# A graph layer's edge sums: fourteen dense tiles to a batch instead of ten, at column offsets taken from the data, with 36 tiles gathered ahead of the first period

## The edit

The number of dense tiles in a period goes from 10 to 14 (a period has 50 tiles, 36 of them gathered or raw, as before), so there are 32 periods instead of 36. The first 36 tiles of all are gathered in six chunks ahead of the first period; the parting of the table and the first 14 block builds, which stood ahead of the gathers' sums, are spread over their ticks. The last 25 tiles are gathered behind the last period. At most 64 tiles are raw, where 71 were. The blocks of a batch no longer have 12 columns each at fixed places: they share 128 columns at offsets read from the data into registers of ScalarE, each block written over the tail of the one before, in a buffer of stride 136 that is set to zero once. The four lanes of the last node tiles are assigned by a small schedule.

```diff
-DN = 10
+DN = 14
 DWIN = 12
-DCOL = DN * DWIN
+DCOL = 128
+STRIDE = 136
 CH = 6
 NCH = 6
+NPRE = 6
+RAWS = 71
...
-    NP = ET // PER
-    REST = ET - NP * PER
-    NS = NP * NCH + 1
+    PRE = NPRE * CH
+    NP = (ET - PRE) // PER
+    REST = ET - PRE - NP * PER
+    NM = NPRE + NP * NCH
+    NS = NM + -(-REST // CH)
     ND = NP * DN
-    NRAW = 2 * NP - 1
+    NRAW = min(RAWS, 2 * NP)
...
-    build_tick = {}
+    build_tick = {b: (PRE - 1) * b // DN for b in range(DN)}
     for b in range(DN, NBUILD):
         half, j = b // DN - 1, b % DN
-        build_tick[b] = HALF * half + (1 + int(1.7 * j) if half < 2 * NP - 2 else j)
+        build_tick[b] = PRE + HALF * half + 1 + int(1.2 * j)
...
+    convert_at = {(PRE - 1) * b // NB: b for b in range(NB)}
...
-        blocks = sb("blocks", [P, HI * DCOL])
+        blocks = sb("blocks", [P, HI * STRIDE])
...
+            pool.wait_ge(m_r, NB)
+            nc.gpsimd.memset(blocks[:, 0:HI * STRIDE // 2], 0.0).then_inc(a_zero, 1)
             pool.wait_ge(flag_set, 1)
...
-                last = nc.tensor.matmul(psD, A[:, int(h), hi - HIS[h][0], :], parts[:, hi, 0:3 * D + 1],
+                last = nc.tensor.matmul(psD, A[:, int(h), hi - HIS[h][0], 0:DCOL], parts[:, hi, 0:3 * D + 1],
...
-                for b in range(DN):
-                    build(b)
                 for p in range(TICKS_ALL):
...
+            def columns_of(batch):
+                return nc.values_load_multi_w_load_instructions(
+                    off_i[0:1, batch * DN:(batch + 1) * DN], engines=[mybir.EngineType.Activation],
+                    min_val=0, max_val=STRIDE - DWIN, skip_runtime_bounds_check_because="the flag says that they are in range")[1]
+
-            def take_block(b):
+            def take_block(b, at):
...
-                nc.scalar.copy(A[:, h, 0:2 * n, j * DWIN:(j + 1) * DWIN].rearrange("p (b i) c -> p b i c", b=2),
+                elif j == 0:
+                    act.wait_ge(a_zero, h + 1)
+                nc.scalar.copy(A[:, h, 0:2 * n, ds(at, DWIN)].rearrange("p (b i) c -> p b i c", b=2),
                                psA[:, :, 0:n * DWIN].rearrange("p b (i c) -> p b i c", c=DWIN)).then_inc(taken, 1)
...
                     if p in build_at:
-                        take_block(build_at[p])
+                        batch, h, j = build_of(build_at[p])
+                        if h == 0 and j == 0:
+                            columns = columns_of(batch)
+                        take_block(build_at[p], columns[j])
...
-                for b in range(NB):
-                    if b < DN:
-                        ready_block(b)
-                    rest_of(b)
-                    if b and covered(b) < b:
-                        low_part(b - 1)
-                    if b + 1 == NB or covered(b + 1) > b:
-                        low_part(b)
+                part_sources()
+                find_places()
                 dve.wait_ge(x_src_in, 16 * NRAW)
...
+                    if p == PRE - 1:
+                        nc.vector.memset(blocks[:, HI * STRIDE // 2:HI * STRIDE], 0.0).then_inc(a_zero, 1)
                     if p + 1 in build_at:
                         ready_block(build_at[p + 1])
+                    if p in convert_at:
+                        b = convert_at[p]
+                        rest_of(b)
+                        if b and covered(b) < b:
+                            low_part(b - 1)
+                        if b + 1 == NB or covered(b + 1) > b:
+                            low_part(b)
...
+            def find_places():
+                nc.vector.tensor_scalar(past, off_b, iota_p[:, 0:1], None, ALU.is_le).then_inc(pos_made, 1)
+                nc.vector.tensor_scalar(off_b[:, :, 0], off_b[:, :, DN - 1], float(DWIN), iota_p[:, 0:1],
+                                        ALU.add, ALU.is_le).then_inc(pos_made, 1)
...
+            def part_sources():
+                nc.vector.tensor_scalar(idx_dense, idx_dense, P - 1, None, ALU.bitwise_and).then_inc(low_made, 1)
+                dve.wait_ge(low_made, 1)
+                nc.vector.tensor_copy(low_dense, idx_dense).then_inc(low_made, 1)
```

More of the change, by code:

```diff
@@ L53, in gnn_kernel, with chunk_period, begins, raw_of @@
     HIS = ((0, HI), (HI, NT))
-    END = NP * TICKS + REST
-    assert D == P and NT % BATCH == 0 and NB % 2 == 0 and 0 < REST <= CH and TAIL and EB * P >= ET
+    END = PRE + NP * TICKS + REST
+    assert D == P and NT % BATCH == 0 and NB % 2 == 0 and 0 < REST and TAIL and EB * P >= ET
     assert all((b - a) % 2 == 0 and (b - a) // 2 * DWIN <= 512 for a, b in HIS)
     def chunk_first(s):
-        return s // NCH * PER + DN + s % NCH * CH if s < NP * NCH else NP * PER
-    def chunk_tiles(s):
-        return CH if s < NP * NCH else REST
-    def is_raw(s, k):
-        return s < NP * NCH - 1 and s % (NCH // 2) == NCH // 2 - 1 and k == CH - 1
+        if s < NPRE:
+            return s * CH
+        if s < NM:
+            return PRE + (s - NPRE) // NCH * PER + DN + (s - NPRE) % NCH * CH
+        return PRE + NP * PER + (s - NM) * CH
+    def chunk_tiles(s):
+        return min(CH, ET - chunk_first(s))
+    def chunk_period(s):
+        return max(s - NPRE, 0) // NCH
+    def begins(r):
+        return PRE + TICKS * r
+    def raw_of(s, k):
+        g, last = divmod(s - NPRE, NCH // 2)
+        return g if last == NCH // 2 - 1 and k == CH - 1 and 0 <= g < NRAW else None
+    def raw_tile(g):
+        return PRE + g // 2 * PER + DN + CH * (NCH // 2) * (g % 2 + 1) - 1
     fills, filled = {}, {}
@@ L85, in settled @@
         return t
-    done = [settled(r * PER) for r in range(NP)]
+    done = [0] + [settled(PRE + r * PER) for r in range(1, NP + 1)]
     origin = [t * P for t in done]
     added, order = {}, 1
[L92 to L97, removed]
+    for s in range(NS):
+        order += 1
+        added["chunk", s] = order
+        if s >= NPRE and (s - NPRE) % NCH == NCH - 1 and s < NM:
@@ L98, in gnn_kernel @@
             order += 1
[L99 to L102, removed]
+            added["dense", chunk_period(s)] = order
             order += 2
-    start, lane, turn = [0] * NT, [t % 2 for t in range(NT)], [t // 2 + 1 for t in range(NT)]
+    start, lane, turn = [0] * NT, [t % 2 for t in range(NT)], [0] * NT
     for r in range(NP - 1):
         fresh = range(done[r], done[r + 1])
+        assert len(fresh) <= 4, (r, len(fresh))
@@ L109, in gnn_kernel @@
         for i, t in enumerate(fresh):
[L110 to L114, removed]
-    TICKS_ALL = start[NT - 1] + 16
+            start[t] = begins(r + 1) + 5 + i * (9 if len(fresh) > 2 else 14)
@@ new lines, in gnn_kernel @@
+    T_LAST = begins(NP)
+    free = [start[t] + 15 for t in range(done[NP - 1] - 2, done[NP - 1])]
+    free = dict(zip((done[NP - 1] % 2, 1 - done[NP - 1] % 2), free)) | {2: T_LAST, 3: T_LAST}
+    after = {}
+    for t in range(done[NP - 1], NT):
+        after[t] = T_LAST + 5
+        if t >= done[NP]:
+            s = next((s for s in range(NM, NS) if settled(chunk_first(s) + chunk_tiles(s)) > t), NS - 1)
+            after[t] = max(after[t], min(T_LAST + CH * (s + 1 - NM), END) - 1)
+        lane[t] = min(free, key=lambda q: (max(free[q], after[t]), -q))
+        start[t] = max(free[lane[t]], after[t], start[t - 1] + 2)
+        free[lane[t]] = start[t] + 15
@@ L117, in nodes_at @@
+    TICKS_ALL = start[NT - 1] + 16
+    before = [None] * NT
+    for t in range(NT):
+        turn[t] = lane[:t + 1].count(lane[t])
+        before[t] = max((i for i in range(t) if lane[i] == lane[t]), default=None)
+        assert before[t] is None or start[t] >= start[before[t]] + 15
+        assert t == 0 or start[t] > start[t - 1]
     def nodes_at(p):
@@ L120, in sums_after @@
     def sums_after(t):
-        if t < NT - 4:
-            r = next(r for r in range(NP) if done[r + 1] > t)
+        r = next((r for r in range(NP) if done[r + 1] > t), NP)
+        if r < NP:
             return added["dense", r], r % 2, origin[r]
-        s = {NT - 4: NCH * (NP - 1) + 3, NT - 3: NCH * (NP - 1) + 3, NT - 2: NS - 2, NT - 1: NS - 1}[t]
-        assert t == NT - 1 or settled(chunk_first(s) + CH) > t
-        return max(added["dense", NP - 1], added["chunk", s]), (NP - 1) % 2, origin[NP - 1]
+        s = next((s for s in range(NM, NS) if settled(chunk_first(s) + chunk_tiles(s)) > t), NS - 1)
+        return added["chunk", s], NP % 2, origin[NP]
     def build_of(b):
@@ L132, in gnn_kernel @@
     NBUILD = 2 * DN * NP
-    build_tick = {}
+    build_tick = {b: (PRE - 1) * b // DN for b in range(DN)}
     for b in range(DN, NBUILD):
         half, j = b // DN - 1, b % DN
-        build_tick[b] = HALF * half + (1 + int(1.7 * j) if half < 2 * NP - 2 else j)
+        build_tick[b] = PRE + HALF * half + 1 + int(1.2 * j)
     build_at = {p: b for b, p in build_tick.items()}
     def applies_at(p):
[L140 to L147, removed]
+        r, o = (p - PRE) // TICKS, (p - PRE) % TICKS
+        if 0 <= r < NP and 2 <= o < HALF:
+            i, n = o - 2, HALF - 2
```

(138 more changed lines are left out.)

107 lines of the change are left out of this document (55 added, 52 removed).

## What the kernel has to compute

```python
h   = relu(layernorm(x))                       # [12500, 128]
msg = relu(h[src] @ W1a.T) @ W1b.T             # one row per edge
agg = segment_sum(msg, dst) / max(count, 1)    # mean over a node's edges
agg = layer_norm(agg, ln1_g, ln1_b)
fx  = layer_norm(h + (h - agg) * w, ln2_g, ln2_b)
out = x + relu(concat([fx, agg], 1) @ W2a.T) @ W2b.T
```

## Where the time went without the edit

| what | value |
|---|---|
| time, median of 3 runs | 1709.66 us (1708.26 to 1711.62) |
| profiled execution: time, span | 1713.34 us, 1711.5 us |
| TensorE matmul busy | 1471.0 us (86%) |
| TensorE weight load busy | 1250.8 us (73%) |
| GpSimd busy | 1259.9 us (74%) |
| VectorE busy | 1094.3 us (64%) |
| ScalarE busy | 805.0 us (47%) |
| chain that ended last | GpSimd 66%, issue 21%, VectorE 6%, TensorE 5% |

### One profiled run, no edit

How to read it: one execution, slowest core, us unless ns; L and a number is a source line. 1 busy time by engine, 2 the same in 40 slices (tenths; PEclk the granted TensorE clock), 3 DMA queues, 4 the chain that set the end, 5 groups by cost and what they waited for, 6 DMA issues and landing times.

```text
span 1711.5 us, 32386 instructions
## 1 busy us (share of the span) xinstructions
PE 1471.0 (86%) x10382; PEld 1250.8 (73%) x10382; DVE 1094.3 (64%) x3755; ACT 805.0 (47%) x1845; POOL 1259.9 (74%) x1310
## 2 busy tenths in 40 slices
PE   4625999899899899899999888989988888999897
PEld 3514888777777777777777777778777777777776
DVE  6796666666666566566666666666666666666654
ACT  4745445444444444444444444444444444444442
POOL 7763777777777777777777777777777777777773
PEclk8956999999999999999999999999999999999996
DMA  8710222222222222222222222222222222222221
GB/s 228 218 42 25 57 60 61 62 61 60 62 62 59 59 62 62 58 63 62 59 63 61 62 60 63 61 60 63 63 61 59 62 62 58 63 63 62 60 59 42
DMA packets 101549, 115.05 MB, mean 67 GB/s; under 512 B 26566, under 2 KB 80570, under 8 KB 101386
## 3 DMA queue, kind: packets, MB, share of 16 engines
q0 software_dynamic: 41632, 85.35, 19.2%
q1 hardware_dynamic: 59754, 27.67, 5.9%
HBM read 100.10 MB, written 12.82 MB: 66 GB/s over the span
## 4 chain that ended last, share of the span: by engine, by line
POOL 66%; issue 21%; DVE 6%; PE 5%; ACT 1%; DMA 0%; DVEq 0%; SPq 0%; ACTq 0%
POOL gh L479 66%; PE ps L537 1%; PE ps L649 1%; DVE blocks L1061 1%; DVE mem L1100 1%; DVE mem L1096 1%; DVE st L1032 0%; PE ps L528 0%; PE ps L625 0%; DMA gh<-in_src_dram 0%; ACT mem L790 0%; PE ps L511 0%; PE ps L587 0%; DMA gh<-messages,idx 0%; PE ps L637 0%
## 5 line engine op out<-in xcount | busy, mean ns | idle before, releaser
L479 POOL DMA_INDIRECT gh<-messages,idx x1230 | 1187.9, 966 | 403.2 <-issue 381.9
L649 PE MATMUL ps<-mem,blocks 128*120 128x385 bf16 x3528 | 781.0, 328 | 0.0
L803 ACT CAST blocks<-ps 128x600 bf16<-128x600 f32 (+1 forms) x720 | 466.7, 648 | 637.5 <-PE ps L637 632.6
L625 PEld LDWEIGHTS ps<-gh 128*128 128x128 f32 x2602 | 435.7, 192 | 151.8 <-DMA gh<-messages,idx 124.1
L625 PE MATMUL ps<-gh 128*128 128x64 f32 x2602 | 466.9, 262 | 58.2 <-DMA gh<-messages,idx 55.8
L649 PEld LDWEIGHTS ps<-mem,blocks 128*120 128x120 bf16 x3528 | 440.2, 134 | 53.7 <-issue 0.2
L637 PE MATMUL ps<-ones_hot 128*128 128x300 bf16 (+1 forms) x1440 | 302.2, 292 | 121.3 <-DVE ones_hot L1111 72.2
L1111 DVE TENSOR_SCALAR ones_hot<-iota_r,key_high 128x600 bf16<-128x600 f16 (+1 forms) x720 | 273.6, 384 | 12.4 <-PE ps L637 12.3
L637 PEld LDWEIGHTS ps<-ones_hot 128*128 128x128 bf16 x1440 | 120.0, 104 | 162.8 <-DVE ones_hot L1111 118.3
L1132 DVE TENSOR_TENSOR nodes<-nodes,ps 128x128 f32 x217 | 62.5, 288 | 205.0 <-PE ps L625 186.3
L1124 DVE TENSOR_REDUCE hot_sum<-gh 128x64 f32<-128x384 f32 (+1 forms) x217 | 172.8, 796 | 1.8 <-issue 0.4
(11 more groups left out here) (184 smaller groups left out, 1671.0 us busy)
## 6 DMA issues: line engine op xcount, KB each, us to landing
gh<-messages,idx POOLq DMA_INDIRECT x1230, 2.5
nodes<-in_x_dram SPq DMA_DIRECT2D x95, 64.0 KB
out_dram<-nodes SPq DMA_DIRECT2D x95, 64.0 KB
mem<-in_x_dram SPq DMA_DIRECT2D x13, 448.0 KB
messages<-mem SPq DMA_DIRECT2D x12, 448.0 KB
mem<-in_x_dram,idx POOLq DMA_INDIRECT x61
messages<-blocks SPq DMA_DIRECT2D x2, 448.0 KB
gh<-in_src_dram SPq DMA_DIRECT2D x1, 768.0 KB
```

What stands on the lines that cost most here:

```text
L479: return nc.gpsimd.indirect_dma_start(out=gat[:, s % 4, k * D:(k + 1) * D], out_offset=None, in_=table, in_offset=bass.IndirectOffsetOnAxi ...
L625: last = nc.tensor.matmul(psS[s % 2], gat[:, s % 4, k * D:(k + 1) * D], hot[:, s % 4, k, :], start=k == 0, stop=k == n - 1)
L649: last = nc.tensor.matmul(psD, A[:, int(h), hi - HIS[h][0], :], parts[:, hi, 0:3 * D + 1], start=hi == 0, stop=hi == NT - 1)
L803: nc.scalar.copy(A[:, h, 0:2 * n, j * DWIN:(j + 1) * DWIN].rearrange("p (b i) c -> p b i c", b=2), psA[:, :, 0:n * DWIN].rearrange("p b (i ...
```

## Timing with the edit

| what | before | after |
|---|---|---|
| time, median | 1710.31 us (1708.26 to 1711.62, 4 runs) | 311,845.02 us (311,841.18 to 311,852.02, 4 runs) |
| after / before | | 182.28, 95% interval 182.05 to 182.51 |
| profiled execution: time, span | 1713.34 us, 1711.5 us | 311,843.33 us, 311,841.3 us |
| TensorE matmul busy | 1471.0 us (86%) | 1405.3 us (0%) |
| VectorE busy | 1094.3 us (64%) | 59,820.4 us (19%) |

What follows compares the result with a forecast made beforehand. The prediction took GpSimd's gathers as the bound: 1710 - 124 (fewer gathers, hidden wait) + 3 (preparation) + 16 (periods behind TensorE), about 1605; with a little early wait left, 1608 us, range 1588 to 1655.

Steps and rivals of the forecast that it cites:

- GpSimd's gathers of the periodic path set the time: On GpSimd: its gathers bound the kernel, with 1149 left after the change at 1.266 us each.
- strongest way to a slower end: ScalarE's casts to register offsets outlast 0.64 us and hold TensorE: 5 us more per period, about 1750 us; slower had 0.04.
- 81 gathers fewer, worth 103 us: On GpSimd: 1149 tiles gathered, 81 fewer at 1.266 us each, saving 103 us, all on the path.
- The 21 us wait during the parting: GpSimd's early wait while the table is parted: 36 tiles gathered meanwhile should hide most of 21.3 us.
- 3 us of longer preparation: Before the first gather: three more checks and eleven small subtractions should give back about 3 us.
- The tail of 26 us: Behind the last gather's start: the 26 us to the kernel's end stays.
- 0.5 us more in a period: In the periods: some run behind TensorE, about 0.5 us each on average, 16 us in all.
- 0.41 + 0.64 = 1.05 us for a turn: Build and cast alternating on one PSUM buffer: 28 turns take 29 us, under a period's 43, but bunched on consecutive ticks.
- 3.3 us of builds against 4.1 us: On TensorE, per period: eight more builds at 0.41 us take 3.3 us of the 4.1 us left idle.

## Looking back

### Why the prediction was wrong

**The main cause.** The changed kernel took 311,845 us because the change made the kernel's own check of its input fail always. The check of the spacing between block offsets takes its minimum on partition 0 only, into a table that was set to zero on all 128 partitions, and compares all 128. The change raised that limit from 0 to 1, and the 127 empty rows are below 1. The flag goes up on every input, and all engines take the branch that adds edges one by one on VectorE: 212,500 times 1.46 us is 310.5 ms, 99.6% of the span. With 1.0 in the empty rows and the limit left at 1 the path that the change was made for, the periods, ran, and the kernel took 1738.8 us; this one is called the mended kernel below (it also has two waits behind the flag, each run once). The kernel before, given nothing but a limit of 1 on an empty column, took 311,962 us, 0.04% from the changed kernel.

**The step that failed** is the first, that GpSimd's gathers of the periodic path set the time: 1149 gathers at 1.266 us. What set it is VectorE's loop over 212,500 edges at 1.46 us. The prediction costed the path that the trace of before shows and took for granted that the change would run it. Even its strongest way to a slower end, casts that hold TensorE and 1750 us, stayed on that path. Nothing in the trace of before showed the other branch, since it had not run; the line that chooses it was in the whole diff, and the prediction counted the checks only as part of 3 us of preparation. The chances of 0.94 for faster rested on the sum alone and left no room for a change of branch.

**The sum, as far as the mended kernel can judge it.** With the flag mended the forecast of 1608 us is still wrong: 1738.8 us, 1.6% slower than before.

- *81 gathers fewer, worth 103 us.* Right in count: 1149 remain. With ten of the fourteen blocks built, so that GpSimd waits for TensorE for only 2.1 us in all, the kernel took 1611.0 us: the saving is there as long as GpSimd leads. That this is so near the forecast of 1608 is in part luck. The forecast held 16 us for the eight more builds of a period, which this run leaves out, so by the same sum it should have come out near 1592; but its gathers took 1.28 us each from the first to the last, not 1.266, about 20 us in all.
- *The 21 us wait during the parting.* It went: in the mended kernel GpSimd's gathers follow each other with no wait for another engine up to 250 us. Part of it came back as slower gathers: 25 of them are busy for 27.4 us between 115 and 150 us, 1.1 us each instead of 0.97. What slows them is not shown; VectorE is busy for 33.2 of those 35 us, but before, between 115 and 130 us, it was as busy (14.4 of 15) beside gathers of 0.97 us.
- *3 us of longer preparation.* The first gather starts at 107.7 us instead of 103.5, so 4.2 us (6.7 in the run with ten blocks built).
- *The tail of 26 us.* From the last gather's start to the end it is 28.6 us.
- *0.5 us more in a period.* This is the term that was mis-sized, by nine times: the mended kernel's period is 47.6 us where 43.0 was measured before, 4.6 us more in each of 32 periods, 147 us for 16. With that alone put right the prediction's sum of 1605 us becomes 1736. GpSimd's waits for TensorE rose from 21 to 153 us and ate the gain.

The prediction's 1750 us for casts that hold TensorE is near the mended kernel's 1738.8, but its reason was that a cast to an offset from a register takes longer, and that is not it: 683 ns on the mean, and 688 with fixed offsets.

Two things lengthen the period, told apart by two runs on the mended kernel. With ten blocks built instead of fourteen, at the old spacing, the time fell by 128 us to 1611.0 us, and the period to 43.1 us. With all fourteen built but the offsets fixed, so that ScalarE reads no registers (and the sums land in wrong columns), it fell by 65 us to 1673.7 us, and the period to 45.2 us. So of the 128 us about half needs the registers, that is the reads (2.2 us at the head of every period) and 44 ns of arithmetic ahead of each cast, and the other half is there without them. The two gains don't add up, because with ten blocks a period has room for the registers: in that run they are still read, and GpSimd is held for 2.1 us only.

Why the builds cost more than forecast can be read from the chain that ended last of the mended kernel (start us, us, what), here two casts and a build:

```profile
1006.32 0.40 ACT blocks L843
1006.72 0.15 issue
1006.88 0.49 ACT nodes L853
1007.37 0.18 ACT small L871
1007.56 0.06 ACT e_sc L884
1007.62 0.04 issue
1007.66 0.69 ACT blocks L843
1008.35 0.14 issue
1008.48 0.42 PE ps L671 x2
1008.90 0.50 PE ps L683 x3
```

Line 671 is the build on TensorE, line 843 its cast on ScalarE, line 683 the apply matmuls; build and cast use the same PSUM buffer, so one waits for the other. The prediction took 0.41 + 0.64 = 1.05 us for a turn. The handing over adds 0.14 us after the cast and about 0.1 us after the build (0.04 of it the arithmetic on the cast's address): the casts of four builds in a row started at 1004.98, 1006.32, 1007.66 and 1009.01 us, 1.34 us apart. And between two casts ScalarE does other work in its fixed order (lines 853, 871 and 884 here), which here is itself on the chain. 28 turns of 1.34 us are 37.5 us, not 29, and with 2.2 us of reads 39.7 us. That is still under the 43.0 us of a period; the other 7.9 us of the measured 47.6 are what the turns wait for in the order of TensorE, ScalarE and VectorE, which no run parts further. TensorE's idle time ahead of the builds rose from 121 to 200 us, and the part of it that a cast ended from 44 to 124 us (before, then the mended kernel):

```profile
L637 PE MATMUL ps<-ones_hot 128*128 128x300 bf16 (+1 forms) x1440 | 302.2, 292 | 121.3 <-DVE ones_hot L1111 72.2
L671 PE MATMUL ps<-ones_hot 128*128 128x300 bf16 (+1 forms) x1792 | 380.9, 295 | 200.0 <-ACT blocks L843 124.2
```

The prediction weighed 3.3 us of builds against 4.1 us in which TensorE was idle. That comparison was of no use: in the mended kernel TensorE is busy for 523 of 600 us, less than the 542 of before, while it is on the chain for 51% of the span. Whether the eight more turns or their closer spacing weigh more was not tried.

### What to carry to other kernels

A kernel with a fast branch and a fallback has a price that the profile of the fast branch doesn't show: read every line of a change that feeds the flag, with the rows that an operation writes beside the rows that the next one reads, before costing the rest. When an engine is to get more work in a loop that it shares with another through one buffer, count whole turns, handing over and other work in order included, and not the busy time that is left; and leave room beside them, since here turns and reads of 39.7 us didn't go into a period of 43.0. Work taken off the leading engine is worth its time only while that engine leads: here 81 gathers fewer gave about 100 us with ten blocks built and nothing with fourteen.

### What the runs showed of the hardware

Fourteen register reads on ScalarE took 2.2 us on the median (157 ns each), and one read on VectorE in the edge loop 0.30 us, nearly twice the 0.16 us of the addition that it serves:

```profile
L1357 DVEq TENSOR_LOAD <-e_h x212500: 300/303/326, 142.3 to 310689.7; - x200
```

The weight load of the apply matmuls got faster with 128 columns in place of 120: 102 ns on the mean for 128 x 128 bf16 in the mended kernel, where 128 x 120 took 134 ns in the kernel before. In that same kernel the builds' loads of 128 x 128 bf16 took 104 ns.

```profile
L649 PEld LDWEIGHTS ps<-mem,blocks 128*120 128x120 bf16 x3528 | 440.2, 134 | 53.7 <-issue 0.2
L637 PEld LDWEIGHTS ps<-ones_hot 128*128 128x128 bf16 x1440 | 120.0, 104 | 162.8 <-DVE ones_hot L1111 118.3
L683 PEld LDWEIGHTS ps<-mem,blocks 128*128 128x128 bf16 x3136 | 313.5, 102 | 117.3 <-issue 2.1
```

The Trainium skill's page "TensorE: Matmul & The Clock Gate" (Weight-path perf modes) says that a faster weight load is on for 128 weights that aren't fp32; the trace agrees in the direction. The faster load changed nothing in the matmuls' pace: three of them in a row take 0.66 us in both kernels (330 ns a matmul on the mean against 328), and their loads run while the matmuls do.
